# Local attention layers: block transposes by VectorE and SBUF transfers in place of TensorE transposes

## The diff under test

VectorE now turns the probabilities in 32x32 blocks: one instruction per tile half of a unit (128x512), written to a new buffer `p_turned`. A block transpose leaves each block in the partitions it came from, so 12 SBUF-to-SBUF transfers per unit (`move`) carry blocks to their partitions in `pT`; blocks that the mask empties aren't carried and stay zero. TensorE's `turn` pieces and the copies from PSUM are gone, and `values` reads `pT` in its new layout. The lists of all engines are new, SyncE gets a list too, and the second staging transfer is split in two (112 and 15 rows).

```diff
+    BLOCK = 32
+    MOVES = [(a, b, 0) for a, b in ((1, 0), (2, 0), (2, 1), (3, 1), (3, 2), (0, 0), (1, 1), (2, 2), (3, 3))]
+    MOVES += [(a, b, 1) for a, b in ((0, 2), (0, 3), (1, 3))]
+    MOVED = 16 * len(MOVES)
...
     ORDER["tensor"] = [
...
+        ("scores", 2, -1), ("project", 5, 0), ("project", 6, 0), ("qk_turn", 1, 0), ("project", 8, 0), ("wo", 0, -2), ("qk_turn", 3, 0),
+        ("project", 7, 0), ("project", 9, 0), ("scores", 3, -1), ("values", 0, -1), ("qk_turn", 2, 0), ("w1", 1, -3), ("w1", 2, -3),
...
     ORDER["vector"] = [
...
+        ("turn", 0, -1), ("qk_turn", 0, 0), ("rotate", 4, 0), ("top", (2, 0), -1), ("top", (2, 1), -1), ("rotate", 5, 0), ("norm", 1, -1),
+        ("res_a", 0, -2), ("turn", 1, -1), ("rotate", 6, 0), ("top", (3, 0), -1), ("rotate", 7, 0), ("qk_turn", 2, 0), ("top", (3, 1), -1),
...
+    ORDER["sync"] = [
+        ("move", 0, -1), ("load_qk", 0, 0), ("stage", 0, -2), ("move", 1, -1), ("load_2", 0, -1), ("load_o", 0, 0), ("load_v", 0, 0),
+        ("load_1", 0, 0), ("move", 2, -1), ("load_cols", 0, 0), ("move", 3, -1),
+    ]
...
-        pT = sb("pT", [P, 2, 2, 2, SEQ])
+        p_turned = sb("p_turned", [P, 2, 4, TILES, UH, BLOCK])
+        pT = sb("pT", [P, 2, 4, TILES, UH, BLOCK])
...
-                sp.dma_start(dst[1:P, :, half:D], stream[0:P - 1, row, :, half:D]).then_inc(staged, 16)
+                for rows in (slice(0, 112), slice(112, P - 1)):
+                    sp.dma_start(dst[rows.start + 1:rows.stop + 1, :, half:D], stream[rows, row, :, half:D]).then_inc(staged, 16)
...
+            def move(n, par, u):
+                sp.wait_ge(turned_32, UNITS * n + u + 1)
+                apart(sp, passed)
+                if n == 0 and u < 2:
+                    sp.wait_ge(cleared, 1)
+                wait(sp, o_full, UNITS * n + u - 1)
+                for a, b, t in MOVES:
+                    sp.dma_start(pT[b * BLOCK:(b + 1) * BLOCK, u % 2, a, t:TILES, :, :],
+                                 p_turned[a * BLOCK:(a + 1) * BLOCK, u % 2, b, t:TILES, :, :]).then_inc(moved[u], 16)
...
-            def turn(n, par, k):
-                u, p = k
-                pe.wait_ge(normed, UNITS * n + u + 1)
-                bank = turn_in(tp_slot(n, "turn", k))
-                for x in range(2):
-                    for t in range(TILES):
-                        at = (x * TILES + t) * P
-                        last = pe.transpose(bank[:, at:at + P], probs[:, u % 2, 2 * p + x, t * P:(t + 1) * P], ident[:, :])
-                last.then_inc(tp_full, 1)
...
             def values(n, par, u):
...
-                copied(tp_taken, tp_slot, n, "turn", [(u, 0), (u, 1)])
+                pe.wait_ge(moved[u], MOVED * (n + 1))
...
-                            last = pe.matmul(o_ps[x * DH:(x + 1) * DH, p, q], keys[:, h * DH:(h + 1) * DH], pT[:, u % 2, p, x, q], start=True, stop=True)
+                            last = pe.matmul(o_ps[x * DH:(x + 1) * DH, p, q], keys[:, h * DH:(h + 1) * DH], pT[:, u % 2, a:b, t, 2 * p + x, :],
+                                             start=True, stop=True)
...
-            def turn(n, par, k):
-                if k[1] == 0:
-                    copy_probs(dve, copy, n, k)
+            def turn(n, par, u):
+                dve.wait_ge(normed, UNITS * n + u + 1)
+                apart(dve, passed)
+                before, unit = (n, u - 2) if u >= 2 else (n - 1, u + 2)
+                wait(dve, moved[unit], MOVED * (before + 1))
+                for t in range(TILES):
+                    last = nc.vector.transpose(p_turned[:, u % 2, :, t, :, :].rearrange("p b h j -> p h b j"),
+                                               probs[:, u % 2, :, t * P:(t + 1) * P].rearrange("p h (b j) -> p h b j", b=4))
+                last.then_inc(turned_32, 1)
```

More of the change, by code:

```diff
@@ L1411, in local_layers @@
     ORDER["tensor"] = [
[L1412 to L1415, removed]
@@ L1416, in local_layers @@
-        ("project", 0, 1), ("project", 1, 1), ("turn", (3, 1), -1), ("scores", 1, 0), ("turn", (3, 0), -1), ("project", 2, 1), ("values", 2, -1),
-        ("w2", 0, -3), ("qk_turn", 7, 0), ("w2", 1, -3), ("project", 3, 1), ("qk_turn", 6, 0), ("xn", 0, -2), ("values", 3, -1), ("turn", (0, 1), 0),
-        ("w1", 0, -2), ("scores", 2, 0), ("turn", (0, 0), 0), ("qk_turn", 0, 1),
+        ("scores", 2, -1), ("project", 5, 0), ("project", 6, 0), ("qk_turn", 1, 0), ("project", 8, 0), ("wo", 0, -2), ("qk_turn", 3, 0),
@@ new lines, in local_layers @@
+        ("project", 7, 0), ("project", 9, 0), ("scores", 3, -1), ("values", 0, -1), ("qk_turn", 2, 0), ("w1", 1, -3), ("w1", 2, -3),
+        ("qk_turn", 5, 0), ("project", 10, 0), ("qk_turn", 4, 0), ("project", 11, 0), ("xs", 0, 1), ("w1", 3, -3), ("w1", 4, -3), ("w1", 5, -3),
+        ("values", 1, -1), ("scores", 0, 0), ("project", 0, 1), ("project", 1, 1), ("qk_turn", 7, 0), ("project", 2, 1), ("xn", 0, -2),
+        ("values", 2, -1), ("scores", 1, 0), ("qk_turn", 6, 0), ("project", 3, 1), ("w2", 0, -3), ("w2", 1, -3), ("qk_turn", 0, 1), ("w1", 0, -2),
@@ L1419, in local_layers @@
+        ("project", 4, 1), ("values", 3, -1),
     ]
     ORDER["scalar"] = [
-        ("o_copy", 3, -2), ("project", 4, 0), ("project", 5, 0), ("project", 6, 0), ("project", 8, 0), ("qk_turn", 1, 0), ("turn", (1, 1), -1),
-        ("project", 7, 0), ("project", 9, 0), ("exp", (2, 0), -1), ("w1", 1, -3), ("exp", (2, 1), -1), ("exp", (3, 0), -1), ("qk_turn", 3, 0),
-        ("w1", 2, -3), ("project", 10, 0), ("qk_turn", 5, 0), ("exp", (3, 1), -1), ("project", 11, 0), ("o_copy", 0, -1), ("w1", 3, -3), ("xs", 0, 1),
@@ L1424, in local_layers @@
-        ("w1", 4, -3), ("w1", 5, -3), ("turn", (2, 1), -1), ("gelu", 0, -3), ("project", 0, 1), ("o_copy", 1, -1), ("project", 1, 1),
-        ("exp", (0, 0), 0), ("turn", (3, 1), -1), ("o_copy", 2, -1), ("project", 2, 1), ("qk_turn", 7, 0), ("exp", (0, 1), 0), ("xn", 0, -2),
-        ("project", 3, 1), ("turn", (0, 1), 0), ("w1", 0, -2), ("exp", (1, 0), 0), ("exp", (1, 1), 0),
+        ("project", 4, 0), ("project", 5, 0), ("o_copy", 3, -2), ("exp", (1, 0), -1), ("project", 6, 0), ("exp", (1, 1), -1), ("exp", (2, 0), -1),
@@ new lines, in local_layers @@
+        ("project", 8, 0), ("qk_turn", 3, 0), ("project", 7, 0), ("qk_turn", 1, 0), ("exp", (2, 1), -1), ("project", 9, 0), ("w1", 1, -3),
+        ("o_copy", 0, -1), ("exp", (3, 0), -1), ("w1", 2, -3), ("qk_turn", 5, 0), ("project", 10, 0), ("exp", (3, 1), -1), ("project", 11, 0),
+        ("xs", 0, 1), ("w1", 3, -3), ("w1", 4, -3), ("w1", 5, -3), ("gelu", 0, -3), ("project", 0, 1), ("project", 1, 1), ("o_copy", 1, -1),
+        ("qk_turn", 7, 0), ("exp", (0, 0), 0), ("o_copy", 2, -1), ("xn", 0, -2), ("project", 2, 1), ("exp", (0, 1), 0), ("project", 3, 1),
@@ L1427, in local_layers @@
+        ("w1", 0, -2),
     ]
     ORDER["vector"] = [
[L1429 to L1432, removed]
@@ L1433, in local_layers @@
-        ("rotate", 1, 1), ("turn", (3, 0), -1), ("rotate", 2, 1), ("res_f", 0, -3), ("norm", 0, 0), ("qk_turn", 6, 0), ("top", (1, 0), 0),
-        ("top", (1, 1), 0), ("w1", 0, -2), ("top", (2, 0), 0), ("entry", 0, 2),
+        ("turn", 0, -1), ("qk_turn", 0, 0), ("rotate", 4, 0), ("top", (2, 0), -1), ("top", (2, 1), -1), ("rotate", 5, 0), ("norm", 1, -1),
+        ("res_a", 0, -2), ("turn", 1, -1), ("rotate", 6, 0), ("top", (3, 0), -1), ("rotate", 7, 0), ("qk_turn", 2, 0), ("top", (3, 1), -1),
@@ L1435, in local_layers @@
+        ("w1", 1, -3), ("norm", 2, -1), ("w1", 2, -3), ("qk_turn", 4, 0), ("turn", 2, -1), ("entry", 0, 2), ("w1", 3, -3), ("ln_stats", 0, -2),
+        ("w1", 4, -3), ("norm", 3, -1), ("ln_apply", 0, -2), ("w1", 5, -3), ("turn", 3, -1), ("top", (0, 0), 0), ("top", (0, 1), 0), ("rotate", 0, 1),
+        ("gates", 0, -3), ("rotate", 1, 1), ("top", (1, 0), 0), ("qk_turn", 6, 0), ("res_f", 0, -3), ("top", (1, 1), 0), ("w1", 0, -2),
+        ("rotate", 2, 1), ("norm", 0, 0), ("rotate", 3, 1),
     ]
@@ L1436, in local_layers @@
     ORDER["gpsimd"] = [
-        ("rotate", 3, 0), ("rotate", 4, 0), ("rotate", 5, 0), ("rotate", 6, 0), ("rotate", 7, 0), ("rope", 0, 1), ("ln_rstd", 0, -2),
-        ("rotate", 0, 1), ("rotate", 1, 1), ("rotate", 2, 1),
+        ("rotate", 0, 0), ("rotate", 1, 0), ("rotate", 2, 0), ("rotate", 3, 0), ("rotate", 4, 0), ("rotate", 5, 0), ("rotate", 6, 0),
+        ("rotate", 7, 0), ("rope", 0, 1), ("ln_rstd", 0, -2),
+    ]
+    ORDER["sync"] = [
+        ("move", 0, -1), ("load_qk", 0, 0), ("stage", 0, -2), ("move", 1, -1), ("load_2", 0, -1), ("load_o", 0, 0), ("load_v", 0, 0),
+        ("load_1", 0, 0), ("move", 2, -1), ("load_cols", 0, 0), ("move", 3, -1),
@@ L1443, in local_layers @@
     START["vector"] = [
[L1444 to L1449, removed]
+        ("turn", 0, -1), ("qk_turn", 0, 0), ("rotate", 4, 0), ("top", (2, 0), -1), ("top", (2, 1), -1), ("rotate", 5, 0), ("norm", 1, -1),
+        ("res_a", 0, -2), ("turn", 1, -1), ("rotate", 6, 0), ("qk_turn", 2, 0), ("top", (3, 0), -1), ("rotate", 7, 0), ("top", (3, 1), -1),
```

(82 more changed lines are left out.)

## What the kernel has to compute

```python
def attn_layer(x, Wqkv, qs, ksc, Wo):
    q, k, v = split(x @ Wqkv)                # 16 heads of 64
    q, k = l2norm(q) * qs, l2norm(k) * ksc   # then rotary tables
    out = local_attention(q, k, v)           # windows of 64 queries
    return out @ Wo

def local_attention(q, k, v):
    # each window of 64 queries sees its own 64 keys and the 64 before
    sim = einsum('bhwie,bhwje->bhwij', bq, bk2) * 8.0
    mask = (it < jb) | (it > jb + w) | (jb == -1)
    attn = softmax(where(mask, -max, sim), -1)
    return einsum('bhwij,bhwje->bhwie', attn, bv2)

for i in range(6):
    x = attn_layer(shift_tokens(x), Wqkv[i], q_scale[i], k_scale[i], Wo[i]) + x
    x = ffn_layer(shift_tokens(x), ln_g[i], ln_b[i], W1[i], b1[i], W2[i], b2[i]) + x
```

## The kernel as it stood

| | us |
|---|---|
| median of 3 runs | 3866.04 (3858.51 to 3867.04) |
| span of the profiled execution | 3864.4 |
| TensorE matmul busy | 3676.7 (95%) |
| VectorE busy | 2739.6 (71%) |
| ScalarE busy | 2354.5 (61%) |
| GpSimd busy | 2226.1 (58%) |

### One profiled run, no edit

How to read it: one execution, slowest core, us unless ns; L and a number is a source line. 1 busy time by engine, 2 the same in 40 slices (tenths; PEclk the granted TensorE clock), 3 DMA queues, 4 the chain that set the end, 5 groups by cost and what they waited for, 6 DMA issues and landing times.

```text
span 3864.4 us, 79529 instructions
## 1 busy us (share of the span) xinstructions
PE 3676.7 (95%) x27354; PEld 2617.3 (68%) x27354; DVE 2739.6 (71%) x9052; ACT 2354.5 (61%) x6994; POOL 2226.1 (58%) x2087
## 2 busy tenths in 40 slices
PE   8899998867899999999999999999999999999998
PEld 6566666634567776777777777777777777777776
DVE  4688878744777777777777777777777777777763
ACT  3455555533566666666676666666666667666663
POOL 1677777763665655655556556565565555655640
PEclk9899999979999999999999999999999999999999
DMA  3777787780000001001000010000100001000000
GB/s 125 181 186 185 186 184 186 185 216 28 4 4 7 30 14 33 12 7 41 6 30 14 5 41 15 23 14 4 41 15 30 7 4 41 16 29 7 4 7 28
DMA packets 111071, 211.79 MB, mean 55 GB/s; under 512 B 22321, under 2 KB 72017, under 8 KB 109137
## 3 DMA queue, kind: packets, MB, share of 16 engines
q0 software_dynamic: 40960, 134.25, 14.7%
q1 hardware_dynamic: 69568, 72.33, 5.9%
q10 hardware_dynamic: 144, 0.13, 0.0%
HBM read 192.00 MB, written 2.10 MB: 50 GB/s over the span
## 4 chain that ended last, share of the span: by engine, by line
PE 70%; issue 2%; DVE 2%; POOL 1%; ACT 1%; DMA 0%; SPq 0%; DVEq 0%; POOLq 0%; ACTq 0%
PE pj L1818 24%; PE pj L1898 12%; PE y_ps L1881 8%; PE y_ps L1907 6%; PE sc L1846 5%; PE o_ps L1872 5%; PE tp L1857 5%; PE tp L1826 4%; PE tp L1796 1%; POOL l_qk_rot L1759 0%; DVE l_probs L2131 0%; DVE l_qk_cos L2092 0%; POOL l_r_q L1764 0%; DMA l_xf<-l_stream 0%; ACT l_probs L1977 0%
## 5 line engine op out<-in xcount | busy, mean ns | idle before, releaser
L1818 PE MATMUL pj<-w_qkv,l_xT 128*128 128x512 f32 x2304 | 1063.4, 598 | 7.3 <-ACT l_qk_sq L1964 5.8
L1759 POOL TENSOR_TENSOR l_qk_rot<-l_qk_cos,l_qk_sin 128x512 f32<-128x512 f32 x376 | 555.3, 1477 | 839.2 <-DVE l_qk_sin L2095 555.8
L1818 PEld LDWEIGHTS pj<-w_qkv,l_xT 128*128 128x128 f32 x2304 | 413.5, 191 | 387.1 <-issue 372.3
L511 POOL DMA_INDIRECT f_rows<-in_emb,f_expert x512 | 506.6, 989 | 224.9 <-issue 144.0
L1977 ACT ACTIVATE l_probs<-l_probs,l_low 128x128 f32<-128x128 f32 x1536 | 594.1, 391 | 2.2 <-DVE l_low L2131 0.4
L1898 PE MATMUL pj<-l_xnT,l_w 128*128 128x256 f32 x2112 | 511.4, 387 | 2.5 <-DVE l_hT L2162 1.2
L1942 ACT ACTIVATE l_qk_raw<-pj 128x512 f32<-128x512 f32 x384 | 227.1, 591 | 431.0 <-PE pj L1818 417.6
L2085 DVE TENSOR_REDUCE l_ss<-l_qk_sq 128x8 f32<-128x512 f32 x384 | 261.3, 680 | 312.7 <-ACT l_qk_sq L1964 167.9
L2131 DVE CUSTOM_DVE_ANT_0 l_probs<-sc,l_shut,l_r_q 128x128 f32<-128x128 f32 x1536 | 440.1, 343 | 52.7 <-PE tp L1857 45.8
L1898 PEld LDWEIGHTS pj<-l_xnT,l_w 128*128 128x128 f32 x2112 | 384.2, 191 | 65.5 <-issue 17.4
L1881 PE MATMUL y_ps<-w_o,l_oT 128*128 128x256 f32 x1536 | 339.6, 379 | 3.5 <-ACT l_oT L1942 3.5
(11 more groups left out here) (341 smaller groups left out, 6957.3 us busy)
## 6 DMA issues: line engine op xcount, KB each, us to landing
w_qkv<-in_L_ffn_Wqkv SPq DMA_DIRECT2D x12, 1024.0 KB, 7.1
l_w<-in_ff_w SPq DMA_DIRECT2D x6, 1408.0 KB, 6.1
f_rows<-in_emb,f_expert POOLq DMA_INDIRECT x512
w_o<-in_L_ffn_Wo SPq DMA_DIRECT2D x6, 1024.0 KB, 5.5
w_qkv<-in_L_ffn_Wqkv SPq DMA_DIRECT2D x12, 512.0 KB, 4.8
l_xf<-l_stream SPq DMA_DIRECT2D x48, 128.0 KB
l_xf<-l_stream SPq DMA_DIRECT2D x48, 127.0 KB
l_w<-in_ff_w SPq DMA_DIRECT2D x6, 768.0 KB, 4.7
```

The costliest lines, as they stand in the source:

```text
L511: pool.indirect_dma_start(rows[:, j % RH, k, :], None, dram["emb"], bass.IndirectOffsetOnAxis(ap=expert[:, n % 2, at:at + 1], axis=0)).the ...
L1759: pool.tensor_tensor(qk_rot[:, i % ROTS, :], qk_cos[:, b, :], qk_sin[:, b, :], ALU.add).then_inc(rotated if s == 0 else pool_front, 1)
L1818: last = pe.matmul(pj[b][:, :], xT[:, k, t * P:(t + 1) * P], w_qkv[:, k, s * INNER + c * 512:s * INNER + (c + 1) * 512], start=(k == 0), s ...
```

## Measured

Faster: a run takes 3.9% less time than it did.

The changed kernel took 3710.45 us (median of 4 runs, 3708.66 to 3712.28) against 3862.93 us for the kernel before beside it: ratio 0.9609, 95% interval 0.9596 to 0.9623, so 3.9% faster. The forecast of 3691 us was 19 us too low; its range of 3660 to 3780 us holds the result.

A forecast was written before the change was run, and what follows sets the result against it. The prediction took TensorE to bound the local layers: 3866 us, less 193 us for the transposes by the chain of waits, plus 18 us of waits, gave 3691 us, range 3660 to 3780 us.

The forecast's parts named there:

- TensorE bounds the stage: Local layers, middle of the stage: TensorE busy for all of a 500 us stretch, so time taken from it shortens the run.
- the transposes cost 4.0 us a step by the chain of waits: TensorE's 32 transposes of probabilities per step: 5% of the span by the chain, 193 us; busy time gave 240.5 us.
- the added work lies beside TensorE: VectorE's block transposes and SyncE's 48 transfers a step: some 47 us and 31 to 34 us of a 56 us step.
- The way named for the other side: SyncE's transfer queue: at 1.3 us a block, 48 need 62 us a step, time near 4150 us; slower had chance 0.15.
- the loss would be some 18 us: TensorE's waits behind weight loads and at both ends of the stage: some 18 us taken off the 193 us gain.

## Looking back

### Why the prediction was right, and where its sum was not

The main cause of the measured outcome: TensorE was busy in every moment of a step of 59.85 us, and the change took 32 transposes out of each of the 48 steps. Two runs show what they are worth: with 32 transposes a step put back on TensorE in the changed kernel the time rose from 3710 to 3817 us and the step to 59.49 us (106 us); with the turning left out of the kernel before the time fell from 3860 to 3742 us (119 us). The step is now 56.99 us, and that makes 122 us of the 155 us between the two profiled runs. 27.5 us more come almost wholly from a shorter filling of the pipeline at the start of the stage, which is the new lists' doing: the first step's attention result was added at 1023.7 us (1051.2 before), at 1020.5 us with the transposes put back, but at 1054.3 us with the new turning in the old lists.

- **That TensorE bounds the stage, and that time taken from it comes off the end.** Right, at full granted clock in the middle of the stage in both kernels.
- **That the transposes cost 4.0 us a step by the chain of waits (193 us in all), not the 5.0 us of the busy time.** Too much, though the chain was the better measure: 32 transposes put back added 3.25 us to TensorE's busy time in a step, and leaving them out of the kernel before took 3.22 us off, some 155 us over 48 steps. TensorE's busy time in a step fell by more, 3.80 us, because the new lists save some of it as well.
- **That the added work lies beside TensorE.** Right: a block transpose took 682 ns (forecast 0.68 to 0.77 us), VectorE works 415.51/500 x 56.99 = 47.4 us of a step (forecast 47), a transfer occupies the queue for 0.59 us (forecast 0.65 to 0.71). With the block transposes left out the time was 3708 us, the same as with them; with the transfers left out 3690 us, and the ordinary step unchanged. The way named for the other side, transfers of 1.3 us each that fill the queue, didn't come.
- **That the loss would be some 18 us, for waits behind weight loads and at both ends of the stage.** This term was mis-sized too, the other way. The largest loss is inside every step: TensorE idles 0.94 us, 47 x 0.94 = 44 us. Most of it is one wait of 0.8 us for VectorE to free a PSUM bank, a release that stands behind row minima and a rotation in VectorE's fixed list. Exchanging just that release with the piece ahead of it gave 3691 us; the rest of the wait moved to the next release. The block transfers behind the weight loads cost only 9 us. At the start, where a loss was forecast, the first step was through 27.5 us earlier.
- **What the sum had no term for: the new lists.** The same turning by VectorE and transfers in the old lists took 3822 us, 39 us less than before, because TensorE's scores then wait 1.6 us in each step for VectorE's row minima. The old lists with the turning left out altogether took 3742 us. The new lists are worth 111 us to the new turning at the one place where it was tried in the old lists. With 32 transposes a step put back on TensorE the new lists still ran in 3817 us, 47 us less than the kernel before: the pipeline fills faster and the step is 0.36 us shorter with as many transposes.

That the forecast of 175 us less came so near to 152 us is in part luck: it put the transposes some 40 us too high and didn't see the loss in each step, and a gain of the new lists that it didn't see either made up for most of that. Which of the changed lists brings the faster filling and the shorter step was not tried, nor whether the wait for VectorE can be made to go altogether.

### What to carry to other kernels

Work moved off a saturated engine can pay less than its own rows show (here 5.0 us a step by busy time, 4.0 by the chain, 3.2 when left out or put back), and less again by the first wait that the shorter step uncovers. Look for that wait where two fixed lists meet (TensorE's scores, VectorE's list, the bank's release), not in the busy shares. A less loaded engine doesn't help if its list puts the release late: leaving out eight block transposes of 0.68 us in each step of VectorE changed nothing, and exchanging two entries of its list gave 19 us. Price a new mechanism together with its order, since in the old order, as placed there, this one gave a quarter of its gain.

### What the runs showed of the hardware

A multiply with both inputs in SBUF on VectorE (128x512) took 898 ns on average after the change, 773 ns before. It isn't the transfers: without them it took 900 ns. One that took 1.57 us started at 2050.82 us, in the middle of this add on GpSimd, in the changed kernel:

```profile
2050.58 1.26 POOL L1798 TENSOR_TENSOR l_qk_rot<-l_qk_cos,l_qk_sin 128x512 f32<-128x512 f32 x1 [2.62 <-PE tp L1865]
```

and it ended 0.55 us after the add did, as if it had waited for it; another one, at whose start (2046.38 us) GpSimd had no 128x512 operation under way, only one of 128x8, took 0.68 us. The Trainium skill, SBUF — State Buffer, section "Who interferes with whom", says that a VectorE instruction with two SBUF inputs contends with a GpSimd instruction that reads SBUF, and that transfers don't contend with a compute engine. The slow multiply beside the add fits the first, and the 900 ns without the transfers the second; that GpSimd causes the difference was not tried. This multiply lies in the piece of VectorE's list that makes TensorE's wait; whether a shorter one would end that wait was not tried.

The 0.5 KB staging transfer that occupied SyncE's queue for 4.73 us before takes 0.595 us after. It is unchanged itself; the transfer of 127 rows ahead of it was split into 112 and 15. With the old lists and the unsplit transfer, turning left out, it still took 4.73 us; with the old lists, the new turning and the split transfer 0.596 us; and in the changed kernel without the block transfers 0.606 us. So neither the lists of the compute engines nor the block transfers make the difference. The Trainium skill, DMA: Bandwidth & Descriptors, section "Why a DMA increments its semaphore by 16 and not by 1", says that a transfer of 127 partitions goes to a single one of the 16 engines, since the number used has to divide the rows. The times here fit that, but the split was not tried by itself.
